# The second passes turn the query with GpSimd's help, batch 0's state update moves to PSUM, and an FFN norm moves to the end

## The chip, the cores and the metric

One Trainium2 chip, one core of it. The metric is device microseconds of one execution of the program. Five engines matter here: PE (TensorE) with its weight loads (PEld), DVE (VectorE), ACT (ScalarE), POOL (GpSimd) and SP (SyncE), which issues all DMAs of this kernel. Everything is float32.

## The reference, cut to what matters

Two sequences (batches) of 2048 tokens and 256 channels go through an attention-like layer with a recurrent state, and then through an FFN that uses two experts of eight. The recurrence is this, for each of 32 heads of 16 values:

```python
def step(Sc, inp):
    a11, a12, bt, k, v = inp
    S0, S1 = (Sc[..., 0], Sc[..., 1])
    r0 = a11[..., None] * S0 + a12[..., None] * S1
    r1 = -a12[..., None] * S0 + a11[..., None] * S1
    Sr = jnp.stack([r0, r1], -1)
    err = v - jnp.sum(k * Sr, -1)
    Sn = Sr + bt[..., None, None] * err[..., None] * k
    return (Sn, Sn)
...
y = jnp.sum(Q * Y, -1).reshape(b, s, DI)
```

So each state value has two components that are rotated, decayed, read with the key `k`, corrected, and read with the query `Q`. Around it:

```python
x = x + _layernorm(_L0_attn_ref(_layernorm(x, axis=-1), ...), axis=-1)
x = x + _layernorm(_L0_ffn_ref(_layernorm(x, axis=-1), ...), axis=-1)
```

The FFN takes the mean of a sequence, chooses two experts by it, and adds `b2` (weighted) at its end, before the last layernorm.

## The kernel before, in words

A sequence is cut into 128 chunks of 16 tokens. A chunk lies on one of the 128 partitions, so one instruction handles token `j` of all chunks at once, with 512 values by 2 components along the free dimension. A rotating frame is used: key and query are rotated, the state is only decayed.

For each batch the order is: norms, convolution and head coefficients; `pass_1`; `chunk_scan`; `pass_2`; group norm, gates, output projection, norms (`gates_and_norms`); router (`choose`). Batch 1 follows batch 0, and batch 0's FFN (64 units, `experts`) is woven into batch 1's instructions on PE and ACT: so many units behind each step, by the table `UNITS`. Batch 1's FFN stands alone at the end.

`pass_1` goes through the 16 tokens of a chunk from the last to the first and builds, for each chunk, a 2x2 matrix (`PSt[:, :, 0:2]`, 2048 values on each partition) and an offset (`PSt[:, :, 2]`). One step on DVE is: `X` = matrix times key (L1230), the value product (L1203), two products that rotate the next key out of PSUM (L1186, L1188), the sum `g` of X's halves (L1236), the sum of the rotated key (L1195), `X` = g times key (L1240), `Z` = g times value (L1244), and the subtraction matrix -= X (L1246). GpSimd adds Z to the offset (L854). It waits for `x_ready` of the next step, so that it runs while DVE does L1203, L1186 and L1188, which each read one operand from PSUM. PE makes the key (L428, 8 matmul instructions of 512 columns) into a PSUM bank that ACT fills with the bias first (L661), and turns `u` (L420, 4 instructions of 128 columns).

`chunk_scan` joins the chunks. PE turns the starts into PSUM (L460), DVE copies them (L1328), and `pass_2` goes through the 16 tokens from first to last. A step on DVE is: two products that decay the state to `sr` (L1337, L1338), `Y` = key times sr (L1342), the sum of Y's halves (L1346), value minus it (L1351), `Y` = key times error (L1355), the new state (L1357), the value product from PSUM (L1312). In between stands the output of the token before: two products of the state with the query's rotation (L1316, twice), their sum (L1320), and the product with the query from PSUM (L1325), written over the key. On PE a step is, in this order in its instruction stream: turn `u` of the next token (L420), the query (L486, 16 instructions of 512 columns), and turning the output of the token two back (L471, 16 instructions of 128 columns), which ACT copies out (L734). `u` has two PSUM banks, so that turning token j+1 waits until DVE's value product of token j-1 is done. In steps 6, 10 and 14 DVE also takes group statistics of four tokens (L1372, four instructions), and those of the last four at the end.

```python
for j in range(L):
    if j + 1 < L:
        token_u(b, L + j + 1, j + 1)      # waits: ut_used >= 2*L*b + i - 1
    if j >= 2:
        pe.wait_ge(kq_used, 2 * L * b + L + j - 1)
```

Batch 0's FFN ends in batch 1 after `chunk_scan` begins. Its last ten units run on PE beside the scan, and then `expert_norm(0)` on DVE adds b2, takes statistics, and adds x1 (L1507 to L1524, with 16 ACT instructions L819), ahead of `pass_2(1)`. PE waits for the FFN's eviction (`f_used`) and then begins the queries. `last_norm` does the same for batch 1, in four blocks inside the last FFN, each after 16 units (L1483 to L1501), and ACT takes a root for each (`block_root`).

Of the kernel before, what the change touches and what calls it, by code (L numbers as in the profile page):

```python
# [15 lines left out]
F32 = mybir.dt.float32  # L16
# [15 lines left out]
KR1, KR2, WR = 3, 5, 4  # L32
# [7 lines left out]
def build(nc, x, wv, wz, wk, wq, wsm, wo, cols, bk_row, bsm_row, dtc_row, rope, ident_d, group_d,  # L40
          wr, w1, b1, w2, b2, out):
    with ExitStack() as ctx:
# [19 lines left out]
        group = sb("group", [P, P])  # L62
        onerow = sb("onerow", [1, P])
# [6 lines left out]
        x1_d = nc.dram_tensor("x1_d", (P, L, DM), F32).ap()  # L70
        ps = ctx.enter_context(nc.psum_tensor("ps", [P, 8, 512], F32))
# [8 lines left out]
        def k2_slot(j):  # L80
            return (0, 2, 1, 3, 4)[j % KR2]
# [3 lines left out]

        y_tok = kz[:, 5120:13312].rearrange("p (j n) -> p j n", j=L)
        hid = kz[:, 3072:5120]
        x2T = kz[:, 5120:9216].rearrange("p (k t) -> p k t", k=KM)
        x1_back = kz[:, 5120:9216].rearrange("p (j d) -> p j d", j=L)
# [11 lines left out]
        x_c = uT[:, L * DM:2 * L * DM].rearrange("p (j d) -> p j d", j=L)  # L101
        x_re = coef[:, 0:L * DM].rearrange("p (j d) -> p j d", j=L)
# [60 lines left out]
        fin_ln = sem("fin_ln")  # L163
        fn_ready = sem("fn_ready")
        x1_stored = sem("x1_stored")
        x1_loaded = sem("x1_loaded")
        k_ready = sem("k_ready")
        x_ready = sem("x_ready")
# [29 lines left out]
        start_used = sem("start_used")  # L198
        yt_ready = sem("yt_ready")
# [39 lines left out]
        def k_bank(b, i):  # L239
            return 2 if b == 0 and i % 2 else 0  # L240

        def u_bank(b, i):
            return (2 if b > 0 and i < L else 4) + i % 2
# [18 lines left out]
        def _(sp):  # L262
# [57 lines left out]
            for b in range(B):  # L320
# [21 lines left out]
                if b > 0:  # L342
                    load_pairs(b - 1, chosen, pairs_for(UNITS[L]), NF // 2)
                    sp.wait_ge(h_ready, b * NF)
                    sp.wait_ge(x1_stored, 16 * b)
                    sp.dma_start(x1_back, x1_d[:]).then_inc(x1_loaded, 16)
                    sp.wait_ge(d_done, b * NF)
                for j in range(3, L):
                    if b > 0 and j == 5:
                        sp.wait_ge(out_ready, b)  # L350
                        sp.dma_start(out[b - 1].rearrange("(c j) d -> c j d", j=L), x1_back).then_inc(out_stored, 16)
# [4 lines left out]
                    if j >= 5:  # L356
                        sp.wait_ge(yt_ready, b * L + j - 4)
# [3 lines left out]
                sp.wait_ge(kq_used, 2 * L * b + 2 * L)  # L361
# [3 lines left out]
            load_pairs(B - 1, chosen, 0, NF // 2)  # L365
# [8 lines left out]
        def _(pe):  # L374
# [38 lines left out]
            def token_u(b, i, j):  # L413
# [3 lines left out]
                if i == L:  # L417
                    pe.wait_ge(mt_ready, b * 2 + 2)
                for g in range(KI):
                    t = tr(ps[:, u_bank(b, i), g * P:(g + 1) * P], uT3[:, g, j * P:(j + 1) * P], ident[:])  # L420
# [10 lines left out]

            def keys(b):
                for i in range(L):
                    if i > 0:
                        token_u(b, i, L - 1 - i)
                        key(b, i)
                    elif b > 0:
                        experts(b - 1, 0, UNITS[0])
# [24 lines left out]
            def turn_y(b, j):  # L463
                pe.wait_ge(kq_used, 2 * L * b + L + j + 1)
# [4 lines left out]
                for g in range(KI):  # L469
                    for i in range(2):  # L470
                        t = mm(ps[:, 6 + j % 2, g * P:(g + 1) * P], k2(j)[:, i, g * P:(g + 1) * P], ident[:],  # L471
# [3 lines left out]
            def queries(b):  # L475
# [3 lines left out]
                for j in range(L):  # L479
# [11 lines left out]
                    if j >= 2:  # L491
                        turn_y(b, j - 2)
                for c in range(2):
                    turn_y(b, L - 2 + c)
                    gate_tile(b, 2 * c)
                    gate_tile(b, 2 * c + 1)

# [109 lines left out]
            for b in range(B):  # L607
# [5 lines left out]
                if b > 0:  # L613
                    token_u(b, 0, L - 1)
                pe.wait_ge(sm_done, b * L + L)
                if b == 0:
                    token_u(b, 0, L - 1)
# [13 lines left out]
        def _(act):  # L631
# [22 lines left out]
            def key_bias(b, i):  # L654
                ahead = 2 if b == 0 else 1
                if i >= ahead:
                    act.wait_ge(kq_used, 2 * L * b + i + 1 - ahead)
# [5 lines left out]
            def values_and_u(b):  # L663
# [18 lines left out]
                if b == 0:  # L682
                    key_bias(b, 1)
# [36 lines left out]
            def passes(b):  # L720
# [7 lines left out]
                if b > 0:  # L728
                    experts(b - 1, UNITS[L], NF)
                    last_root(b - 1)  # L730
                    act.wait_ge(out_stored, 16 * b)
                for j in range(L):
# [5 lines left out]
                    if j == 6:  # L738
                        act.wait_ge(xl_loaded, b * 16 + 16)
                        for q in range(L):  # L740
# [5 lines left out]
            def silu(b, i):  # L746
                act.wait_ge(z_ready, b * NV + i + 1)
                if i == 2:
                    act.wait_ge(kq_used, 2 * L * b + 2 * L)
# [28 lines left out]
            def experts(b, first, last):  # L778
# [8 lines left out]
                for i in range(first, last):  # L787
# [26 lines left out]
            def last_root(b):  # L814
                act.wait_ge(fin_vec, b + 1)
                af(t1, mv[:, :, 1], ACT.Sqrt, bias=eps5).then_inc(fin_act, 1)
                act.wait_ge(fin_ln, b + 1)
                for j in range(L):
                    af(r_tok[:, j], r_tok[:, j], ACT.Identity, scale=rs2[:, j:j + 1], bias=nb[:, j:j + 1]  # L819
                       ).then_inc(fn_ready, 1)  # L820
# [4 lines left out]
            for b in range(B):  # L825
# [11 lines left out]
                else:  # L837
                    for i in range(2, L):
# [7 lines left out]
        def _(pool):  # L846
            Z = tmp[:, 3072:4096].rearrange("p (a n) -> p a n", a=2)
            for b in range(B):
                for i in range(1, L - 1):
                    pool.wait_ge(z1_ready, b * (L - 1) + i)  # L850
                    pool.wait_ge(x_ready, b * (L - 1) + i + 1)
                    if i >= 2:
                        pool.wait_ge(sum_ready, b * (L - 2) + i - 1)
                    nc.gpsimd.tensor_tensor(PSt[:, :, 2], PSt[:, :, 2], Z, ALU.add).then_inc(sum_ready, 1)  # L854

        @block.vector
        def _(dve):
# [313 lines left out]
            def pass_1(b):  # L1172
# [24 lines left out]
                def value(i):  # L1197
# [3 lines left out]
                    if i >= 3:  # L1201
                        dve.wait_ge(z1_ready, b * (L - 1) + i - 2)
                    tt(by_head(vs[i % 2], 0), by_head(ps[:, u_bank(b, i), :], 0), wide(cf[:, CVS, L - 1 - i]), MUL).then_inc(ut_used, 1)  # L1203

                rotate(0, 0)
# [3 lines left out]
                rotate(1, 0)  # L1209
                k = k1(0)  # L1210
                dve.wait_ge(k_ready, b * L + 1)
                at["x"] = mark(tt(X, k.unsqueeze(2).to_broadcast([P, 2, 2, DI]),
                                  k.unsqueeze(1).to_broadcast([P, 2, 2, DI]), MUL))
                rotate(1, 1)
                value(1)
                after(at["x"])
# [384 lines left out]
```

## Time and profile before

| what | value |
|---|---|
| time, median of 3 runs | 1646.98 us (1646.07 to 1648.22) |
| the profiled execution: its own time | 1647.95 us |
| its span in the profile | 1645.5 us |
| PE busy | 1257.3 us, 76% |
| DVE busy | 1279.7 us, 78% |
| ACT busy | 431.7 us, 26% |
| POOL busy | 68.0 us, 4% |
| mean granted PE clock | 0.887 of full |

The stages by DVE's instructions, in us from the start of the span: `pass_1(0)` 162 to 369, `chunk_scan(0)` to 416, `pass_2(0)` 418 to 613, then norms and router to about 700; `pass_1(1)` about 855 to 1054, `chunk_scan(1)` to 1101.5, `expert_norm(0)` to 1123.2, `pass_2(1)` to 1317; the last FFN 1410 to 1645.

A busy time is the sum of an engine's instruction durations. A row of the timeline gives the start, the duration, the engine and line, and in brackets the idle time in front with what ended it. DVE's instructions overlap a little at their ends, so the distance from start to start is less than the duration. The granted clock is that of PE alone: 1.0 is 2.4 GHz, 0.5 is 1.2 GHz.

### The profile page before, as it was taken

How to read it: one execution, taken by the hardware profiler on the slowest of the kernel's cores; microseconds unless marked ns; L12 is line 12 of the kernel's file. 1: busy time of each engine (PE TensorE's matmuls, PEld its weight loads, DVE VectorE, ACT ScalarE, POOL GpSimd, SP SyncE). 2: the span in 40 equal slices, each digit the busy share in tenths (PEclk: the TensorE clock that was granted, in tenths of full speed). 3: DMA queues.
4: the chain of work that ended last, by engine and by line, in shares of the span. 5: the costliest groups of instructions: out<-in, count | busy, mean ns of one | idle time of the engine just before them, and what ended most of it. 6: DMA issues, size and time to landing. Idle time of an engine off the chain costs nothing. (4 is left out here: it accounts for less than half of the span.)

```text
span 1645.5 us, 12367 instructions
## 1 busy us (share of the span) xinstructions
PE 1257.3 (76%) x4124; PEld 737.1 (45%) x4124; DVE 1279.7 (78%) x1995; ACT 431.7 (26%) x660; POOL 68.0 (4%) x32
## 2 busy tenths in 40 slices
PE   3970555503788888589599999897878886899997
PEld 1540222202344445345356666563444453566665
DVE  4899999998999985779989999899999948000111
ACT  2442000000002015245443322232020143333332
POOL 0000111110000000000001111100000000000000
PEclk9995766756799999779799999998999998999999
DMA  4000101003011120210022232223111100222221
GB/s 154 1 7 0 51 39 47 29 0 128 13 51 39 39 91 17 103 58 7 0 90 90 90 104 76 102 76 129 51 52 39 37 16 1 96 77 77 77 70 72
DMA packets 51677, 94.35 MB, mean 57 GB/s; under 512 B 4640, under 2 KB 39840, under 8 KB 50720
## 3 DMA queue, kind: packets, MB, share of 16 engines
q1 hardware_dynamic: 51616, 93.58, 16.3%
q8 instruction: 33, 0.54, 0.1%
q14 instruction: 28, 0.23, 0.0%
HBM read 73.64 MB, written 19.92 MB: 57 GB/s over the span
## 5 line engine op out<-in xcount | busy, mean ns | idle before, releaser
L486 PE MATMUL ps<-wshare,uT 128*128 128x512 f32 x512 | 247.6, 640 | 54.3 <-DVE kz L1325 54.2
L593 PE MATMUL ps<-kz 128*128 128x256 f32 x1024 | 243.8, 381 | 15.0 <-ACT kz L799 13.3
L579 PE MATMUL ps<-kz 128*128 128x512 f32 x512 | 245.6, 603 | 5.7 <-DMA kz<-in_w 3.2
L593 PEld LDWEIGHTS ps<-kz 128*128 128x128 f32 x1024 | 195.3, 191 | 97.7 <-issue 61.0
L486 PEld LDWEIGHTS ps<-wshare,uT 128*128 128x128 f32 x512 | 102.4, 205 | 179.8 <-issue 119.8
L428 PE MATMUL ps<-wshare,xnT 128*128 128x512 f32 x256 | 147.0, 728 | 29.1 <-ACT ps L661 29.1
L799 ACT ACTIVATE kz<-ps,small 128x512 f32<-128x512 f32 x128 | 87.6, 686 | 307.5 <-PE ps L579 307.3
L1483 DVE TENSOR_TENSOR kz<-ps,b_s 128x256 f32<-128x256 f32 x16 | 6.3, 413 | 180.7 <-PE ps L593 180.7
L579 PEld LDWEIGHTS ps<-kz 128*128 128x128 f32 x512 | 99.1, 194 | 84.0 <-issue 75.6
L420 PE MATMUL ps<-ident,uT 128*128 128x128 f32 x256 | 44.4, 304 | 97.5 <-DVE work L1203 59.4
L734 ACT ACTIVATE kz<-ps 128x512 f32<-128x512 f32 x32 | 19.1, 597 | 371.2 <-PE ps L471 371.2
L854 POOL TENSOR_TENSOR work<-work 128x1024 f32<-128x1024 f32 x28 | 67.8, 2421 | 979.6 <-DVE work L1230 979.6
L428 PEld LDWEIGHTS ps<-wshare,xnT 128*128 128x128 f32 x256 | 58.3, 239 | 98.0 <-issue 64.7
L409 PE MATMUL ps<-wshare,uT 128*128 128x352 f32 x256 | 81.6, 476 | 11.2 <-DVE coef L979 11.2
L420 PEld LDWEIGHTS ps<-ident,uT 128*128 128x128 f32 x256 | 33.2, 155 | 114.9 <-DVE work L1203 65.5
L661 ACT ACTIVATE ps<-bk_s 128x1024 f32<-128x1024 f32 x32 | 32.8, 1027 | 181.1 <-DVE wshare L1188 180.9
L1316 DVE TENSOR_TENSOR work<-work,coef 128x1024 f32<-128x1024 f32 x64 | 77.8, 1218 | 0.1
L471 PEld LDWEIGHTS ps<-ident,kz 128*128 128x128 f32 x512 | 64.5, 198 | 23.7 <-issue 13.9
L1240 DVE TENSOR_TENSOR work<-work,kz 128x2048 f32<-128x2048 f32 x30 | 72.6, 2420 | 0.1
L471 PE MATMUL ps<-ident,kz 128*128 128x128 f32 x512 | 65.3, 283 | 8.6 <-DVE kz L1325 8.6
L531 PE MATMUL ps<-wo_s,work 128*128 128x256 f32 x256 | 61.1, 400 | 12.3 <-DVE work L871 12.3
L1230 DVE TENSOR_TENSOR work<-work,kz 128x2048 f32<-128x2048 f32 x30 | 68.8, 2292 | 1.2
(253 smaller groups left out, 1835.0 us busy)
## 6 DMA issues: line engine op xcount, KB each, us to landing
kz<-in_w SPq DMA_DIRECT2D x128, 256.0 KB, 2.9
kap_d<-kz SPq DMA_DIRECT2D x26, 512.0 KB, 2.7
kz<-kap_d SPq DMA_DIRECT2D x26, 512.0 KB, 3.3
uT<-in_x SPq DMA_DIRECT2D x8, 512.0 KB, 5.4
wshare<-in_wq SPq DMA_DIRECT2D x2, 2048.0 KB, 7.8
kz<-in_x SPq DMA_DIRECT2D x2, 2048.0 KB, 12.8
coef<-in_x SPq DMA_DIRECT2D x2, 2048.0 KB, 7.8
wshare<-in_wk SPq DMA_DIRECT2D x2, 1024.0 KB, 11.2
```

The source lines that it names most:

```text
L409: t = mm(ps[:, 4 + j % 4, 0:NSM * H], uT3[:, k, j * P:(j + 1) * P], wsm_s[:, k, :], start=(k == 0), stop=(k == KI - 1))
L420: t = tr(ps[:, u_bank(b, i), g * P:(g + 1) * P], uT3[:, g, j * P:(j + 1) * P], ident[:])
L428: t = mm(ps[:, k_bank(b, i) + c, :], xnT[:, k, j * P:(j + 1) * P], wk_s[:, k, c, :], start=False, stop=(k == KM - 1), skip_group_check=True)
L471: t = mm(ps[:, 6 + j % 2, g * P:(g + 1) * P], k2(j)[:, i, g * P:(g + 1) * P], ident[:], start=(i == 0), stop=(i == 1))
L486: t = mm(ps[:, 2 * (j % 2) + c, :], uT3[:, k, j * P:(j + 1) * P], wq_s[:, k, c, :], start=(k == 0), stop=(k == KI - 1))
L579: t = mm(ps[:, 4 + i % 2, :], w1_r[r][:, k, (f % 2) * P:(f % 2 + 1) * P], x2T[:, k, n * 512:(n + 1) * 512], start=(k == 0), stop=(k == KM ...
L593: t = mm(ps[:, 6 + q // 2, (q % 2) * DM:(q % 2 + 1) * DM], hbuf(i)[:, q * P:(q + 1) * P], w2_r[r][:, f % 2, :], start=(f == 0 and q % 2 == ...
L799: af(hbuf(i), ps[:, 4 + i % 2, :], ACT.Gelu, bias=b1_s[:, f // FT, f % FT:f % FT + 1]).then_inc(h_done, 1)
L854: nc.gpsimd.tensor_tensor(PSt[:, :, 2], PSt[:, :, 2], Z, ALU.add).then_inc(sum_ready, 1)
L1230: tt(X, PSt[:, :, 0:2], kb, MUL).then_inc(x_ready, 1)
L1240: at["x"] = mark(tt(X, g.unsqueeze(2).to_broadcast([P, 2, 2, DI]), kb, MUL))
L1316: at["o"] = mark(tt(by_head(X[:, i], 1), by_head(st, 1), wide(cf[:, H_ + 2 * i:H_ + 2 * i + 2, j]), MUL))
```

## The change

Three parts.

1. `pass_2`, both batches: the query is rotated, not the state. Two products of the query in PSUM with the coefficients (`turn`) go to scratch (`q_parts`); GpSimd adds the halves of each, in two instructions of 512 (`turned_ready`), into a buffer `qb`; one product on DVE with the state (`product`) is the output. `turn(j + 1)` stands behind `Y` of step j. DVE's sum L1320 is gone. GpSimd waits, for token j, for `turn(j)`, for `Y` of step j (`ym_ready`), and for PE's turning of token j-2 (`yt_ready`), since `qb` has two buffers. PE turns outputs three tokens back, not two. The key ring has 3 slots, not 5, and a slot is loaded when `k2_used` says that its key was read. Group statistics of step 14 stand behind the loop.
2. `pass_1(0)`: the matrix lies in PSUM banks 4 to 7. DVE reads it there, and in place of L1246 PE adds minus X to it with a matmul with minus the identity (`update`, 8 instructions of 512 columns each step, in two halves). L1240 is two instructions of 1024. The products that rotate the next key stand behind Z. The key has one PSUM pair, not two. GpSimd no longer waits for `x_ready`. Only the last step subtracts on DVE. Batch 1's `pass_1` is as before, but for the order of a few instructions at its start.
3. Batch 0's FFN norm: its result goes to DRAM (`f_d`, 2 MB, and `b2_d`) in batch 1, and comes back, with x1 (2 MB), in the last FFN. There DVE does the norm (`first_norm`) ahead of `last_norm`'s blocks; ACT takes the root behind the activation of unit 8. The 16 ACT instructions L819 are gone, their work is on DVE.

```diff
-KR1, KR2, WR = 3, 5, 4
+KR1, KR2, WR = 3, 3, 4
...
+            def update(i):
+                X = tmp[:, 0:2048].rearrange("p (a i n) -> p a i n", a=2, i=2)
+                for a in range(2):
+                    pe.wait_ge(upd_ready, 2 * i + a + 1)
+                    for c in range(2):
+                        t = mm(ps[:, 4 + 2 * a + c, :], ident[:] if i == 0 else nident[:], X[:, a, c],
+                               start=(i == 0), stop=True, skip_group_check=True)
+                t.then_inc(state_ready, 1)
...
             def turn_y(b, j):
-                pe.wait_ge(kq_used, 2 * L * b + L + j + 1)
+                pe.wait_ge(yp_ready, b * L + j + 1)
...
-                    if j >= 2:
-                        turn_y(b, j - 2)
+                    if j >= 3:
+                        turn_y(b, j - 3)
...
+                if b > 0:
+                    pool.wait_ge(d_done, b * NF)
+                for j in range(L):
+                    pool.wait_ge(kq_used, 2 * L * b + L + j + 1)
+                    pool.wait_ge(ym_ready, b * L + j + 1)
+                    if j >= 2:
+                        pool.wait_ge(yt_ready, b * L + j - 1)
+                    for i in range(2):
+                        w = q_parts(j)[i]
+                        t = nc.gpsimd.tensor_tensor(qb(j)[:, i], w[:, 0:512], w[:, 512:1024], ALU.add)
+                    t.then_inc(turned_ready, 1)
...
+                def turn(j):
                     dve.wait_ge(kq_ready, 2 * L * b + L + j + 1)
+                    if j >= 2:
+                        dve.wait_ge(turned_ready, b * L + j - 1)
+                    q = by_head(ps[:, 2 * (j % 2):2 * (j % 2) + 2, :], 1)
+                    for i in range(2):
+                        w = by_head(q_parts(j)[i].rearrange("p (a n) -> p a n", a=2), 1)
+                        t = tt(w, q, wide(cf[:, H_ + i:H_ + i + 3:2, j]), MUL)
+                    t.then_inc(kq_used, 1)
+
+                def product(j):
+                    dve.wait_ge(turned_ready, b * L + j + 1)
+                    tt(qb(j), qb(j), st, MUL).then_inc(yp_ready, 1)
...
+                    tt(Y, k, sr, MUL).then_inc(ym_ready, 1)
+                    if j + 1 < L:
+                        turn(j + 1)
+                    dve.wait_ge(ym_ready, b * L + j + 1)
+                    at["e"] = mark(tt(Y[:, 0], Y[:, 0], Y[:, 1], ADD))
+                    if j + 1 < L:
+                        value(j + 1)
```

In `pass_1(0)` a step reads now:

```diff
+                    if b == 0:
+                        M = ps[:, 4:8, :].rearrange("p (a c) n -> p a c n", a=2)
+                        dve.wait_ge(state_ready, i)
...
+                    if b == 0 and more:
+                        for a in range(2):
+                            tt(X[:, a], g[:, a].unsqueeze(1).to_broadcast([P, 2, DI]), k, MUL).then_inc(upd_ready, 1)
...
+                    product(i, g)
+                    if b == 0 and more:
+                        rotate(i + 1, 0)
+                        rotate(i + 1, 1)
+                        rotated(i + 1)
```

And in the last FFN, on SP's queue and on ACT:

```diff
-            load_pairs(B - 1, chosen, 0, NF // 2)
+            load_pairs(B - 1, chosen, 0, WR)
+            sp.wait_ge(f_stored, 16)
+            sp.dma_start(f_back, f_d[:]).then_inc(f_loaded, 16)
+            sp.wait_ge(b2_stored, 16)
+            sp.dma_start(b2_back, b2_d.to_broadcast([P, DM])).then_inc(b2_loaded, 16)
+            sp.wait_ge(x1_stored, 16)
+            sp.dma_start(x1_back, x1_d[:]).then_inc(x1_loaded, 16)
+            load_pairs(B - 1, chosen, WR, 14)
+            sp.wait_ge(out_ready, 1)
+            sp.dma_start(out[0].rearrange("(c j) d -> c j d", j=L), x1_back).then_inc(out_stored, 16)
+            load_pairs(B - 1, chosen, 14, NF // 2)
...
+                    if i == 8 and b == B - 1:
+                        first_root()
```

## Rows read from the trace of the kernel before

**Rows 1.** Busy time by stage: us, PE, PEld, DVE, ACT, POOL busy (instructions), PE clock, DMA share, GB/s

```profile
170.00:368.00 198.00, 87.58 (x158) 36.54 (x156) 197.34 (x140) 13.36 (x13) 33.85 (x14) 0.67 0.08 32
418.00:612.00 194.00, 160.75 (x568) 89.89 (x568) 188.82 (x208) 20.76 (x36) 0.00 (x0) 0.91 0.12 39
1123.00:1316.00 193.00, 159.29 (x567) 88.51 (x568) 188.86 (x209) 20.76 (x36) 0.00 (x0) 0.94 0.17 59
```

**Rows 2.** Timeline of one step of `pass_1(0)`: start, us, engine, line, output and inputs

```profile
278.80 2.29 DVE L1230 TENSOR_TENSOR work<-work,kz 128x2048 f32<-128x2048 f32 x1
281.01 0.68 DVE L1203 TENSOR_TENSOR work<-ps,coef 128x512 f32<-128x512 f32 x1
...
285.07 6.68 PE L428 MATMUL ps<-wshare,xnT 128*128 128x512 f32 x8 [2.21 <-ACT ps L661]
286.13 2.29 DVE L1240 TENSOR_TENSOR work<-work,kz 128x2048 f32<-128x2048 f32 x1
...
291.79 2.29 DVE L1230 TENSOR_TENSOR work<-work,kz 128x2048 f32<-128x2048 f32 x1
```

**Rows 3.** Timeline of GpSimd and DVE in the last two steps of `pass_1(0)`

```profile
345.99 0.68 DVE L1203 TENSOR_TENSOR wshare<-ps,coef 128x512 f32<-128x512 f32 x1
346.20 2.34 POOL L854 TENSOR_TENSOR work<-work 128x1024 f32<-128x1024 f32 x1 [10.65 <-DVE work L1230]
...
359.10 1.22 DVE L1236 TENSOR_TENSOR work<-work 128x1024 f32<-128x1024 f32 x1
359.20 3.32 POOL L854 TENSOR_TENSOR work<-work 128x1024 f32<-128x1024 f32 x1 [10.65 <-DVE work L1230]
360.36 4.31 DVE L1240 TENSOR_TENSOR work<-work,kz 128x2048 f32<-128x2048 f32 x1
```

**Rows 4.** Timeline of a step of `pass_2(0)`, PE and DVE

```profile
468.37 7.13 PE L486 MATMUL ps<-wshare,uT 128*128 128x512 f32 x16 [1.72 <-DVE kz L1325]
...
470.62 0.68 DVE L1312 TENSOR_TENSOR work<-ps,coef 128x512 f32<-128x512 f32 x1
471.22 0.68 DVE L1337 TENSOR_TENSOR work<-work,coef 128x512 f32<-128x512 f32 x1
...
475.34 1.95 PE L471 MATMUL ps<-ident,kz 128*128 128x128 f32 x16
...
477.12 0.60 PE L420 MATMUL ps<-ident,uT 128*128 128x128 f32 x4
...
479.30 1.22 DVE L1355 TENSOR_TENSOR work<-kz,work 128x1024 f32<-128x1024 f32 x1
...
480.56 1.23 DVE L1357 TENSOR_TENSOR work<-work 128x1024 f32<-128x1024 f32 x1
481.70 0.68 DVE L1312 TENSOR_TENSOR work<-ps,coef 128x512 f32<-128x512 f32 x1
```

**Rows 5.** Timeline of PE alone: queries after pauses of different length

```profile
420.94 8.67 PE L486 MATMUL ps<-wshare,uT 128*128 128x512 f32 x16
...
504.50 9.63 PE L486 MATMUL ps<-wshare,uT 128*128 128x512 f32 x16 [4.63 <-DVE kz L1325]
...
1209.59 8.66 PE L486 MATMUL ps<-wshare,uT 128*128 128x512 f32 x16 [4.64 <-DVE kz L1325]
```

**Rows 6.** Timeline between `chunk_scan(1)` and `pass_2(1)`

```profile
1101.50 0.35 DVE L1507 TENSOR_SCALAR b_s<-b_s,small 128x256 f32<-128x256 f32 x1
...
1116.47 1.04 PE L460 MATMUL ps<-ident,work 128*128 128x128 f32 x8
...
1123.23 1.22 DVE L1328 COPY work<-ps 128x1024 f32<-128x1024 f32 x1
```

**Rows 7.** Groups by line: busy us, mean ns, idle before

```profile
L1372 DVE BATCH_NORM_STATS2 small<-kz 128x6 f32<-128x512 f32 x32 | 22.2, 692 | 7.4 <-ACT kz L734 6.6
```

**Rows 8.** DMA issues: count, KB each, us to landing

```profile
kz<-in_x SPq DMA_DIRECT2D x2, 2048.0 KB, 12.8
```

**Rows 9.** Timeline of ACT in the last FFN, unit 8

```profile
1439.92 0.69 ACT L799 ACTIVATE kz<-ps,small 128x512 f32<-128x512 f32 x1 [2.15 <-PE ps L579]
```

More of the change, by code:

```diff
@@ L239, in k_bank, with q_parts @@
         def k_bank(b, i):
-            return 2 if b == 0 and i % 2 else 0
+            return 0
         def u_bank(b, i):
-            return (2 if b > 0 and i < L else 4) + i % 2
+            return (2 if i < L else 4) + i % 2
+        def q_parts(j):
+            if j % 2 == 0:
+                return tmp[:, 0:1024], tmp[:, 1024:2048]
+            return work[:, 2048:3072], tmp[:, 2048:3072]
         def hbuf(i):
@@ L436, in keys @@
                         key(b, i)
+                        if b == 0:
+                            update(i - 1)
                     elif b > 0:
@@ L654, in key_bias @@
             def key_bias(b, i):
-                ahead = 2 if b == 0 else 1
-                if i >= ahead:
-                    act.wait_ge(kq_used, 2 * L * b + i + 1 - ahead)
+                if i >= 1:
+                    act.wait_ge(kq_used, 2 * L * b + i)
                 else:
@@ L739, in passes @@
                         act.wait_ge(xl_loaded, b * 16 + 16)
-                        for q in range(L):
+                    if 6 <= j < 14:
+                        for q in range(2 * j - 12, 2 * j - 10):
                             af(r_tok[:, q], r_tok[:, q], ACT.Identity, scale=rs1[:, q:q + 1], bias=nb1[:, q:q + 1]
@@ L812, in block_root, with first_root @@
                 af(t1[:, 4 * n:4 * n + 4], mv[:, 4 * n:4 * n + 4, 1], ACT.Sqrt, bias=eps5).then_inc(fin_act, 1)
-            def last_root(b):
-                act.wait_ge(fin_vec, b + 1)
+            def first_root():
+                act.wait_ge(fin_vec, 1)
                 af(t1, mv[:, :, 1], ACT.Sqrt, bias=eps5).then_inc(fin_act, 1)
[L817 to L820, printed above, removed]
             act.wait_ge(consts_loaded, 16 * 9)
@@ L837, in _ @@
                 else:
-                    for i in range(2, L):
+                    for i in range(1, L):
                         key_bias(b, i)
@@ L1227, in pass_1 @@
                     more = i + 1 < L
-                    after(at["p"])
+                    if b == 0:
+                        M = ps[:, 4:8, :].rearrange("p (a c) n -> p a c n", a=2)
+                        dve.wait_ge(state_ready, i)
+                    else:
+                        M = PSt[:, :, 0:2]
+                        after(at["p"])
                     dve.wait_ge(k_ready, b * L + i + 1)
-                    tt(X, PSt[:, :, 0:2], kb, MUL).then_inc(x_ready, 1)
+                    tt(X, M, kb, MUL).then_inc(x_ready, 1)
                     if more:
                         value(i + 1)
+                    if more and b > 0:
                         rotate(i + 1, 0)
@@ L1451, in choose @@
                 dve.wait_ge(pool_ready, b + 1)
+                if b > 0:
+                    dve.wait_ge(b2_stored, 16 * b)
                 link(v.tensor_reduce(psum1, ps[0:1, 5, 0:L], AX.X, ADD))
@@ L1501, in last_norm, with output_bias @@
                             tt(x1_tok[:, j], r_tok[:, j], x1_tok[:, j], ADD).then_inc(out_ready, 1)
-            def expert_norm(b):
-                x1 = x1_back
+            def output_bias(b):
                 b2c = b2_s[:, 0]
@@ L1540, in _ @@
                 if b > 0:
-                    expert_norm(b - 1)
+                    output_bias(b - 1).then_inc(b2_ready, 1)
                 pass_2(b)
```

229 lines of the change are left out of this document (126 added, 103 removed).

## The prediction

> **What bounds the kernel now.** I read busy time by stage first, to see which engine fills which stage. In `pass_1(0)` DVE is busy 197.3 of 198 us and PE 87.6; in the two second passes DVE is busy 188.8 of 194 and 188.9 of 193, PE 160.8 and 159.3 [rows 1]. DVE sets these stages, but PE has only some 34 us of room in a second pass and 110 in `pass_1(0)`. Then I read the timeline of one step of each pass, for what stands between one start and the next, because the change swaps single instructions there. Last I read the rows of GpSimd, since the change gives it work inside the loop.
>
> **Prices on DVE.** From start to start, 512 elements cost 0.60 us (470.62 to 471.22) and 1024 elements 1.14 (480.56 to 481.70) [rows 4]; 2048 cost 2.21 (278.80 to 281.01) [rows 2]. An instruction that waits for the one right before it costs about 0.12 more: L1355 to L1357 is 1.26 for 1024 [rows 4]. The value products and the rotations already read PSUM at these prices, so the matrix in PSUM costs no more.
>
> **Part 2, pass_1(0).** A step is 12.99 us (278.80 to 291.79) [rows 2]. The new one is X 2.21, value 0.60, g 1.26 (X's second half waits on it at once), two halves of X 2.27, Z 1.14, rotations 1.14 and 1.26, their sum 1.26: 11.14. The saving is 1.85 in each of 14 steps, 25.9 us. In the last step before, GpSimd's addition took 3.32 instead of 2.34, and L1240 4.31 instead of 2.29, because the rotations that used to give GpSimd free time were missing [rows 3]. Now GpSimd starts right behind Z, under the last rotations, and those 2.0 us go too. At the start, rotate(1) stands behind more instructions and a key that PE makes later; I put 0.9 for it. Net -27.0.
>
> Does PE keep up? A query of 16 instructions of 512 columns takes 7.13 us at the full clock [rows 4], so 0.43 each. The 8 of an update need 3.4: from the end of X's first half (1.2 us after its start) to 4.9. DVE needs the matrix 2.27 + 1.14 + 2.40 + 1.26 = 7.1 after that start. With key (3.4) and turning (0.6) PE works 7.5 of 11.1 us. Its pauses are at most about 2.1 us, and the step holds. With the clock at half, PE would need 14.8, and set the step; that is a rival below.
>
> **Part 1, the second passes.** DVE's own step falls from 11.07 us (468.37 to 479.44 on PE, which waits for DVE once a step [rows 4]) to 10.2: one 1024 sum less, and four dependences that are now direct. But the step is no longer DVE's alone. PE may turn u of token j+1 only when value(j-1) is done; the query of token j stands behind that in PE's stream; `turn(j)` needs the query; and value(j) stands behind `turn(j)` on DVE. That is a ring, and it costs: wake-up 0.06, turning and query 0.44 + 7.03, wake-up of DVE 0.10, two products of `turn` 2.27, sum of Y 0.60, value 0.68. Sum 11.2. Before, the query was used more than a step later, and the ring had slack. So DVE waits about 1 us a step, and the sum that was saved buys nothing.
>
> Next, GpSimd. For token j it waits for PE's turning of token j-2, which PE does right after the query of token j+1. L471 ends 1.79 us after the query's end (468.37 + 7.13 = 475.50; 475.34 + 1.95 = 477.29) [rows 4]; GpSimd starts some 0.13 later (359.20, where DVE, which waited for the same instruction, starts at 359.10 [rows 3]), so 1.9 us after the query's end. DVE reaches the sum of Y 2.37 after it (0.10 + 2.27), and that sum reads two operands from SBUF. 
>
> The Trainium skill (SBUF — State Buffer, Who interferes with whom) says the same of a VectorE instruction with two SBUF inputs against a GpSimd one that reads SBUF: the second to start is blocked for the whole of the first. It also gives (GPSIMD Engine Reference, Elementwise) 4497 ns for 2048 elements; an estimate with the 2.34 of this trace is 1.28 for 512, and the step would be 11.91.
>
> **The clock.** PE pauses from the end of L471 until value is done. Before, the pause in front of the query was 1.72 us, with the turning of u ahead of it, and the query took 7.13 [rows 4]. In steps with group statistics it was 4.63, and the query took 9.63 and 8.66: the granted clock had fallen to 1.2 GHz and came back in mid-query [rows 5]. After, the pause is 3.04 + 0.60 + 0.68 + 0.06 - 1.62 = 2.76 us, and then only 0.4 us of turning comes before the query. No row has this length. The bounds are no loss (as after 1.72) and 2.5 (as 504.50). I take 1.6 (8.67 and 8.66 against 7.03) in some 11 of 14 steps, because the pause is 60% longer than one that just holds, and with group statistics it is longer still. That is 18 us a pass.
>
> **Sum of a second pass.** From the copy of the starts to the last statistics: first query 9.5 (it starts cold, 8.67 [rows 5]), 14 steps of 11.88 = 166.3, group statistics in the loop 2.4 (4 x 0.61 each, half of it in DVE's slack), and the tail: from the last `turn` 2.3 + 1.2 + 0.7 + 2.5, then the last step 1.2 + 1.1 + 1.3 + 1.4 + 2.5 and the last product 1.2, then turning, copy and four statistics (692 ns each [rows 7]) 5.6: 21.0. Total 199.2. Before it was 194.7 in batch 0 (418.1 to 612.8 in the profile) and 193.8 in batch 1: +4.5. In batch 1 the first query finds PE warm, 2 us less: +3.4. With the clock +22.5 and +21.4.
>
> **Part 3.** `expert_norm` took DVE from 1101.50 to 1123.23. But the starts are turned only after PE's FFN units and the first query, and that ends at 1117.51 [rows 6]. So batch 1's pass starts at 1117.6, and of 21.7 us only 5.6 are won. In the last FFN DVE has room: until 16 units are done it waits (a unit is 3.4 us). Late could be ACT's root behind unit 8, at 1440.6 [rows 9]: the loads of 2 MB (12.8 us each at worst [rows 8]) are issued at about 1410, statistics need 13 us, so about 1436. Cost 0.5 for two more ACT table loads; if DVE is late, ACT and PE wait, up to 5. What SP's queue holds back, pair 4, is due only 27 us in.
>
> **Total**: -27.0 + 22.5 + 21.4 - 5.6 + 0.5 = +11.8; 1647.95 + 11.8 = 1659.8 for the profiled execution, which lies 1.0 above the median. I say 1660.
>
> **Rivals.**
> - *The clock holds* (other side). The same, without 36 us: -24.2, so 1623. For it: 2.76 is nearer to 1.72 than to 4.63. Against it: in `pass_1(0)` before, where PE paused 2.21 us after a turning, the key of 8 instructions took 6.68 instead of 3.5 [rows 2]. It decides at 0.87 us a step over the 28 steps: below that mean loss the kernel is faster. The Trainium skill (TensorE: Matmul & The Clock Gate, rules for kernel authors) tolerates a pause somewhat longer than 2.76 us between bursts; by that rule it is this rival.
> - *GpSimd does not hold up DVE* (its work falls elsewhere). Step 11.2, pause 2.1, the clock mostly holds: another 9.4 less in each pass, 1604; with a few falls 1618. Against it: [rows 3].
> - *The change does what it says*, step 10.2 in the second passes, 14 less again in each: 1576. Only if the query did not bind, against the 7.13 of [rows 4].
> - *PE is late in pass_1(0) too*, or the root stalls the FFN: 14.8 against 11.1 in all 14 steps is +52; some of them, 1675 to 1710. For it: the clock is 0.67 there now [rows 1]; against it: the pauses shrink to 2.1.
>
> **Chances.** Forecast 0.57 (own range 1648 to 1672), clock holds wholly or in large part 0.20, no hold-up by GpSimd 0.11, as it says 0.04, later still 0.08. The range 1614 to 1672 leaves out the last two and a part of the third. A measurement of this kernel tells 0.2%, 3.3 us, from no change. Faster 0.33; same 0.06, the mix where half of the steps lose clock; slower 0.61.
>
> **What the profile of after would show.** `pass_1(0)` some 27 us shorter, steps of 11.1, no DVE idle before the X product; if it waits for PE there, the second step of the sum is wrong. In the second passes: DVE idle before `turn`, released by PE L486, about 1 us or more a step; the sum of Y's halves at 1.3 instead of 0.69 us, GpSimd rows partly above 1.25; queries of about 8.7 us, a clock under 0.9; steps alternating between 11.9 and 13.5. Queries of 7.1 throughout would mean the first rival, a sum of Y at 0.69 the second, no idle before `turn` the third.

## The result and the profile after

The changed kernel takes 1663.49 us (median of 4, 1661.08 to 1664.17) against 1647.03 (median of 4). The ratio is 1.0097, with a 95% interval of 1.0079 to 1.0114: 16 us slower. The forecast was 1660, by the mechanism that it named. Three executions among all those that follow (2038, 2304 and 2749 us) were slow ones of a kind that any kernel can show, and the medians leave them out.

The stages of the profile after (span 1659.0) stand below, as busy time by stretch: `pass_1(0)`, then the two second passes. The columns are those of [rows 1].

```profile
160.00:340.00 180.00, 125.87 (x296) 53.70 (x296) 176.44 (x147) 15.42 (x15) 32.92 (x14) 0.91 0.09 38
389.00:608.60 219.60, 176.32 (x577) 95.19 (x576) 189.15 (x192) 22.35 (x38) 46.24 (x32) 0.88 0.14 49
1112.00:1332.00 220.00, 177.90 (x575) 95.30 (x573) 190.15 (x192) 22.35 (x38) 46.13 (x32) 0.87 0.14 49
```

In a second pass DVE has as much work as before [rows 1], spread over 26 us more: it is idle for 30 us of 220. The granted clock is 0.88 and 0.87. In `pass_1(0)` PE does 126 us of work instead of 88, the clock rises from 0.67 to 0.91, and DVE is almost as busy as before (98% of the stretch against 99.7%) in a stage that is 26 us shorter.

A step of `pass_2(0)` after, in the timeline (it answers to [rows 4]):

```profile
492.12 2.35 DVE L1412 TENSOR_TENSOR work<-ps,coef 128x1024 f32<-128x1024 f32 x2
493.46 2.94 POOL L900 TENSOR_TENSOR kz<-work 128x512 f32<-128x512 f32 x2 [10.71 <-PE ps L512]
494.39 0.88 DVE L1439 TENSOR_TENSOR work<-work 128x512 f32<-128x512 f32 x1
...
495.93 0.66 PE L450 MATMUL ps<-ident,uT 128*128 128x128 f32 x4 [2.64 <-DVE work L1403]
496.42 8.73 PE L527 MATMUL ps<-wshare,uT 128*128 128x512 f32 x16
...
504.98 1.95 PE L512 MATMUL ps<-ident,kz 128*128 128x128 f32 x16
505.19 2.36 DVE L1412 TENSOR_TENSOR work<-ps,coef 128x1024 f32<-128x1024 f32 x2 [2.12 <-PE ps L527]
507.11 2.94 POOL L900 TENSOR_TENSOR kz<-work 128x512 f32<-128x512 f32 x2 [10.71 <-PE ps L512]
507.46 1.46 DVE L1439 TENSOR_TENSOR work<-work 128x512 f32<-128x512 f32 x1
```

L1412 is `turn`. DVE waits 2.12 us for the query (L527), which took 8.73 instead of 7.03. GpSimd (L900) starts 1.92 us after `turn`, behind the turning of an output (L512), and the sum of Y's halves (L1439) takes 1.46 instead of 0.68 beside it. PE then pauses 2.64 us until the value product (L1403) is done. Over both passes, two answers for one line (durations in ns, minimum/median/maximum) and two rows of the groups by line (busy us, mean ns, idle before):

```profile
L1439 DVE TENSOR_TENSOR work<-work x32: 681/1460/1467, 399.8 to 1319.1; 128x512 f32<-128x512 f32 x32
L1445 DVE TENSOR_TENSOR work<-work x16: 675/1151/1158, 401.0 to 1312.3; 128x512 f32<-128x512 f32 x16
L1412 DVE TENSOR_TENSOR work<-ps,coef 128x1024 f32<-128x1024 f32 x64 | 75.3, 1219 | 55.6 <-PE ps L527 55.6
L527 PE MATMUL ps<-wshare,uT 128*128 128x512 f32 x512 | 269.9, 689 | 0.0
```

Most steps are held up: the median of L1439 is its slow value. 55.6 us of DVE's time go into the wait for the query.

A step of `pass_1(0)` after (it answers to [rows 2]):

```profile
264.60 0.68 DVE L1250 TENSOR_TENSOR work<-ps,coef 128x512 f32<-128x512 f32 x1
...
266.45 2.36 DVE L1326 TENSOR_TENSOR work<-work,kz 128x1024 f32<-128x1024 f32 x2
267.73 5.40 PE L467 MATMUL ps<-work,nident 128*128 128x512 f32 x8 [1.94 <-DVE work L1326]
...
273.63 2.29 DVE L1313 TENSOR_TENSOR work<-ps,kz 128x2048 f32<-128x2048 f32 x1
275.84 0.68 DVE L1250 TENSOR_TENSOR wshare<-ps,coef 128x512 f32<-128x512 f32 x1
```

The step is 11.24 us (264.60 to 275.84), and DVE waits for nobody. Even at 5.40 us the update (L467) ends at 273.13, 0.5 before the product that needs it (L1313, 273.63).

The start of `pass_2(1)` (it answers to [rows 6]), and ACT's root in the last FFN (to [rows 9]):

```profile
1110.81 1.04 PE L501 MATMUL ps<-ident,work 128*128 128x128 f32 x8
1111.88 1.23 DVE L1421 COPY work<-ps 128x1024 f32<-128x1024 f32 x1 [7.49 <-PE ps L501]
```

```profile
1453.72 0.69 ACT L836 ACTIVATE kz<-ps,small 128x512 f32<-128x512 f32 x1 [2.15 <-PE ps L621]
...
1455.72 0.31 ACT L855 ACTIVATE small<-small 128x16 f32<-128x16 f32 x1
...
1456.13 0.25 DVE L1611 RECIPROCAL small<-small 128x16 f32<-128x16 f32 x1 [9.81 <-ACT small L855]
```

From the end of `chunk_scan(1)` (1096.0) to the copy of the starts it is 15.9 us; before it was 21.8. DVE now waits there for PE. In the last FFN DVE waits 9.8 us for ACT's root, and PE's L621 takes 221.3 us from its first start to its last end, as before.

| term (us) | predicted | in the profile |
|---|---|---|
| `pass_1(0)`, first rotation to last addition | -27.0 | 206.1 to 179.9: -26.1 |
| `pass_2(0)`, copy of the starts to last statistics | +22.5 | 194.7 to 219.3: +24.7 |
| `pass_2(1)` | +21.4 | 193.7 to 220.1: +26.4 |
| start of `pass_2(1)` | -5.6 | -5.9 |
| last FFN | +0.5 | 0 |
| sum | +11.8 | +19.1 |

The spans differ by 13.5, the medians by 16.5. The profiled execution was the lowest of the four, and its `pass_1(0)` began 2.7 us earlier than before, ahead of anything on the list. In the six kernels of experiments 1 to 6, with the same code up to there, `pass_2(0)` begins at 391.1 to 393.1 and not at 389.2, so some 2 us or more of the difference belong to that one execution. Two stretches that are not on the list are shorter: from the last statistics of `pass_2(0)` to `pass_1(1)` 227.7 us instead of 229.0, and from those of `pass_2(1)` to the end 326.9 instead of 328.5; in both, the group norm takes 4.1 us instead of 5.2. With them the sum is +16.2, against +16.5 of the medians.

### The profile page after: what moved, and what is told of

Read it like the earlier page. It is cut to its first block and busy times, and to the rows that moved or that the text cites. A ratio compares the mean times of both kernels' runs of the same rounds, so it can differ in the third digit from the quotient of the medians.

```text
span 1659.0 us, 12655 instructions
## 1 busy us (share of the span) xinstructions
PE 1309.5 (79%) x4244; PEld 759.3 (46%) x4244; DVE 1256.0 (76%) x1980; ACT 425.5 (26%) x645; POOL 159.4 (10%) x96
## 5 line engine op out<-in xcount | busy, mean ns | idle before, releaser
L527 PE MATMUL ps<-wshare,uT 128*128 128x512 f32 x512 | 269.9, 689 | 0.0
L621 PE MATMUL ps<-kz 128*128 128x512 f32 x512 | 245.2, 603 | 4.5 <-DVE coef L1026 2.5
L527 PEld LDWEIGHTS ps<-wshare,uT 128*128 128x128 f32 x512 | 111.3, 223 | 136.1 <-issue 136.1
L458 PE MATMUL ps<-wshare,xnT 128*128 128x512 f32 x256 | 118.4, 606 | 56.5 <-ACT ps L699 56.5
L621 PEld LDWEIGHTS ps<-kz 128*128 128x128 f32 x512 | 99.1, 194 | 82.6 <-issue 74.2
L900 POOL TENSOR_TENSOR kz<-work 128x512 f32<-128x512 f32 x64 | 92.4, 1465 | 458.4 <-PE ps L512 259.2
L768 ACT ACTIVATE kz<-ps 128x512 f32<-128x512 f32 x32 | 19.1, 597 | 433.9 <-PE ps L512 433.9
L1412 DVE TENSOR_TENSOR work<-ps,coef 128x1024 f32<-128x1024 f32 x64 | 75.3, 1219 | 55.6 <-PE ps L527 55.6
L458 PEld LDWEIGHTS ps<-wshare,xnT 128*128 128x128 f32 x256 | 47.3, 194 | 106.6 <-ACT ps L699 58.6
L438 PE MATMUL ps<-wshare,uT 128*128 128x352 f32 x256 | 81.3, 475 | 11.2 <-DVE coef L1026 11.2
L467 PE MATMUL ps<-work,nident 128*128 128x512 f32 x112 | 60.3, 688 | 27.2 <-DVE work L1326 27.2
L512 PEld LDWEIGHTS ps<-ident,kz 128*128 128x128 f32 x512 | 65.0, 200 | 27.1 <-DVE kz L1417 14.7
L512 PE MATMUL ps<-ident,kz 128*128 128x128 f32 x512 | 66.4, 285 | 11.0 <-DVE kz L1417 10.9
L573 PE MATMUL ps<-wo_s,work 128*128 128x256 f32 x256 | 61.2, 401 | 12.3 <-DVE work L918 12.3
```

Of the source, the lines that this page charges most:

```text
L438: t = mm(ps[:, 4 + j % 4, 0:NSM * H], uT3[:, k, j * P:(j + 1) * P], wsm_s[:, k, :], start=(k == 0), stop=(k == KI - 1))
L458: t = mm(ps[:, k_bank(b, i) + c, :], xnT[:, k, j * P:(j + 1) * P], wk_s[:, k, c, :], start=False, stop=(k == KM - 1), skip_group_check=True)
L512: t = mm(ps[:, 6 + j % 2, g * P:(g + 1) * P], qb(j)[:, i, g * P:(g + 1) * P], ident[:], start=(i == 0), stop=(i == 1))
L527: t = mm(ps[:, 2 * (j % 2) + c, :], uT3[:, k, j * P:(j + 1) * P], wq_s[:, k, c, :], start=(k == 0), stop=(k == KI - 1))
L573: t = mm(ps[:, 4 + j % 4, 0:DM], y2(n)[:, g, q * P:(q + 1) * P], wo_s[:, g, :], start=(g == 0), stop=(g == KI - 1))
L621: t = mm(ps[:, 4 + i % 2, :], w1_r[r][:, k, (f % 2) * P:(f % 2 + 1) * P], x2T[:, k, n * 512:(n + 1) * 512], start=(k == 0), stop=(k == KM ...
```

## The experiments

All times are medians beside the kernel before on the same chip (1647.68, 1647.54 and 1647.51 us in the three groups: experiments 1 to 4; 5 and the single parts; 6 and parts 2 and 3). The ratio is to it, with its 95% interval.

**1. GpSimd earlier.** PE turns outputs two tokens back.

```diff
-                    if j >= 3:
-                        turn_y(b, j - 3)
+                    if j >= 2:
+                        turn_y(b, j - 2)
...
```

> The changed kernel, but PE turns outputs two tokens back instead of three, so that GpSimd finds its buffer free earlier. Theory (GpSimd's addition meets DVE's sum of Y's halves, which lengthens the ring and PE's pause, and the longer pause costs the clock): GpSimd now starts right behind the product Y, while DVE waits for the query or reads PSUM; the sum of Y's halves takes 0.69 us again instead of 1.46, the difference to the step after it 0.69 instead of 1.15, PE's pause falls from 2.65 to about 2.1 us, and a step of a second pass goes from 13.65 to about 11.2. If the clock holds in all steps, 28 x 2.4 = 67 us less: 1596; if it falls in some, up to 1618. Middle 1604. Rival (GpSimd's place does not matter, the clock alone does): the pause stays above 2 us and queries stay at 8.7, 1655 to 1664.

Measured: 1621.12 (0.984, 0.9822 to 0.9857). The timeline of a step:

```profile
434.59 2.49 POOL L899 TENSOR_TENSOR kz<-work 128x512 f32<-128x512 f32 x2 [8.68 <-DVE work L1434]
435.16 1.95 PE L512 MATMUL ps<-ident,kz 128*128 128x128 f32 x16
435.36 2.35 DVE L1411 TENSOR_TENSOR work<-ps,coef 128x1024 f32<-128x1024 f32 x2 [0.90 <-PE ps L527]
437.63 0.68 DVE L1438 TENSOR_TENSOR work<-work 128x512 f32<-128x512 f32 x1
...
438.97 0.66 PE L450 MATMUL ps<-ident,uT 128*128 128x128 f32 x4 [1.86 <-DVE work L1402]
439.46 7.03 PE L527 MATMUL ps<-wshare,uT 128*128 128x512 f32 x16
...
446.53 2.35 DVE L1411 TENSOR_TENSOR work<-ps,coef 128x1024 f32<-128x1024 f32 x2 [0.90 <-PE ps L527]
```

GpSimd starts while DVE waits and runs on under `turn`, which reads PSUM. The sum is back at 0.68, PE's pause is 1.86, the query takes 7.03, and the step is 11.17 us (435.36 to 446.53): the ring by itself. The total lies 3 us above the expected span, since I had taken 2.4 us from all 28 steps. In each pass four steps hold or follow group statistics; they take 12.97, 13.16, 12.98 and 12.84 us in batch 0, against 14.24, 13.07, 13.45 and 13.98 in the changed kernel: 2.8 less in all, not 9.6 (4.3 less in batch 1). A pass's first full step did not gain either (12.87 in batch 0, as in the changed kernel), and its last gained 1.3.

**2. The pause filled.** Four matmul instructions more in each step; their result is overwritten.

```diff
                         turn_y(b, j - 3)
+                    if 0 < j < L - 1:
+                        pe.wait_ge(kq_used, 2 * L * b + L + j)
+                        for c in range(2):
+                            mm(ps[:, 2 * ((j + 1) % 2) + c, :], uT3[:, 0, j * P:(j + 1) * P], wq_s[:, 0, c, :],
+                               start=True, stop=True)
```

> The changed kernel with work added: behind each turning of an output PE does four more matmul instructions of 512 columns (1.7 us), whose result the next query overwrites. GpSimd's hold-up of DVE stays as it is, only PE's pause is filled: from 2.65 to about 0.9 us. Theory (the pause costs the clock, the clock costs 1.7 us a step): queries take 7.0 to 7.1 us instead of 8.73, steps 11.9 instead of 13.65, 28 x 1.75 = 49 us less at most: 1615 to 1628, with a granted clock above 0.95 in the passes. Rival (the queries are slow for another reason, such as DVE reading PSUM beside them): no gain, 1660 to 1668.

Measured: 1637.10 (0.9937, 0.9919 to 0.9954), with a granted clock of 0.96 in `pass_2(0)` (0.88 without the extra work). The timeline:

```profile
560.86 2.35 DVE L1417 TENSOR_TENSOR work<-ps,coef 128x1024 f32<-128x1024 f32 x2 [0.43 <-PE ps L527]
562.44 1.88 PE L537 MATMUL ps<-wshare,uT 128*128 128x512 f32 x4
562.78 2.95 POOL L905 TENSOR_TENSOR kz<-work 128x512 f32<-128x512 f32 x2 [9.01 <-PE ps L512]
563.13 1.47 DVE L1444 TENSOR_TENSOR work<-work 128x512 f32<-128x512 f32 x1
...
564.16 7.03 PE L527 MATMUL ps<-wshare,uT 128*128 128x512 f32 x16
```

PE does more work and the kernel is 26 us faster. The hold-up stays (1.47), the query takes 7.03, a steady step 11.95. The clock's part of a step is therefore 13.65 - 11.95 = 1.70 us, GpSimd's 11.95 - 11.17 = 0.78. The total missed the expected span by 9. The steps that hold or follow statistics gained next to nothing (14.23, 13.16, 13.45 and 13.17): behind the statistics PE still pauses 2.73 us, and the two queries there take 8.52 and 8.73 in batch 0. The last step of a pass gained nothing either, so that in batch 0 9 of 14 steps had the 1.7.

**3. The ring opened.** PE turns u behind the query.

```diff
                 for j in range(L):
-                    if j + 1 < L:
-                        token_u(b, L + j + 1, j + 1)
...
                         turn_y(b, j - 3)
+                    if j + 1 < L:
+                        token_u(b, L + j + 1, j + 1)
```

> The changed kernel, but in PE's stream the turning of u for token j+1 stands behind the query of token j and the turning of an output, not ahead of the query. The query then no longer stands behind DVE's value product. Theory (the ring through value, u and query sets the step): a step is DVE's own, 10.2 to 10.9 us, DVE no longer waits for the query, and PE's 9.5 us of work leave it a pause of about 1 us, in which the clock holds: 28 x 2.8 to 3.4 less, 1568 to 1586; with GpSimd still meeting the sum of Y's halves, the upper end. Rival (DVE's wait comes from the query's own duration or from its PSUM pair, not from the turning of u): no gain, 1655 to 1664.

Measured: 1594.81 (0.968, 0.9662 to 0.9697). The timeline:

```profile
487.23 2.35 DVE L1412 TENSOR_TENSOR work<-ps,coef 128x1024 f32<-128x1024 f32 x2
487.45 2.50 POOL L900 TENSOR_TENSOR kz<-work 128x512 f32<-128x512 f32 x2 [8.00 <-issue]
489.50 1.00 DVE L1439 TENSOR_TENSOR work<-work 128x512 f32<-128x512 f32 x1
...
497.74 2.34 DVE L1412 TENSOR_TENSOR work<-ps,coef 128x1024 f32<-128x1024 f32 x2
```

DVE no longer waits: the wait for the query is 3.9 us over both passes instead of 55.6, and the step is 10.51. Of that 0.3 is GpSimd's: it now starts just after `turn` and ends at 489.95, and the sum, begun at 489.50, takes 1.00. The mechanism holds; the total is 9 us above the expected span, since the four steps with statistics (two in each pass) take 13.27 to 13.62, where I had counted 10.2 to 10.9.

**4. Both.** Edits 1 and 3 together.

```diff
-                    if j + 1 < L:
-                        token_u(b, L + j + 1, j + 1)
...
-                    if j >= 3:
-                        turn_y(b, j - 3)
+                    if j >= 2:
+                        turn_y(b, j - 2)
+                    if j + 1 < L:
+                        token_u(b, L + j + 1, j + 1)
...
```

> Both edits together: u turned behind the query, and outputs turned two tokens back. Theory: DVE's own step without GpSimd's hold-up, 10.2 to 10.4 us in both second passes: 1568 to 1575, some 5 to 18 us below the kernel with the first edit alone if GpSimd still held up DVE there, equal to it if not. Rival (PE becomes the bound instead, 9.5 us of work plus waits for DVE): steps of 11 or more, 1590 or above.

Measured: 1593.68 (0.9671, 0.965 to 0.9692), the same as experiment 3 within the interval; steps of 10.50, the sum at 1.00. The hold-up that is left comes from GpSimd's start behind Y, not from the turning of outputs. The total missed by 19 us, for two reasons: the four steps with statistics (13.29 to 13.63), some 11 us, and this hold-up of 0.3 in the other steps. It lies where the rival had it, but not by the rival's mechanism, since no steady step is 11 or more.

**5. One exchange on DVE.** In the changed kernel, the value product ahead of the sum.

```diff
+                    if j + 1 < L:
+                        value(j + 1)
                     dve.wait_ge(ym_ready, b * L + j + 1)
                     at["e"] = mark(tt(Y[:, 0], Y[:, 0], Y[:, 1], ADD))
-                    if j + 1 < L:
-                        value(j + 1)
```

> The changed kernel with two neighbouring DVE instructions exchanged: the value product of token j+1 stands ahead of the sum of Y's halves instead of behind it. The value product reads PSUM, and PE's turning of u hangs on it, so the ring loses the 0.60 us of the sum and GpSimd's hold-up of 0.78: 0.06 + 0.44 + 7.03 + 0.10 + 2.27 + 0.68 = 10.6 us, with a pause of PE of about 1.3 us, in which the clock holds. The sum of Y's halves is still held up by GpSimd, but on DVE's own path, which is 10.6 to 11.1. Theory: steps of 10.6 to 11.1 instead of 13.65, 1592 to 1604. Rival (the hold-up only moves to DVE's own path and PE's pause stays long enough for the clock to fall): 1615 or above.

Measured: 1627.14 (0.9877, 0.986 to 0.9893): outside the expected 1592 to 1604. Two steps of the timeline:

```profile
509.45 0.66 PE L450 MATMUL ps<-ident,uT 128*128 128x128 f32 x4 [2.12 <-DVE work L1403]
509.95 8.73 PE L527 MATMUL ps<-wshare,uT 128*128 128x512 f32 x16
...
520.97 2.94 POOL L900 TENSOR_TENSOR kz<-work 128x512 f32<-128x512 f32 x2 [10.97 <-PE ps L512]
520.99 0.68 DVE L1403 TENSOR_TENSOR wshare<-ps,coef 128x512 f32<-128x512 f32 x1
521.59 1.21 DVE L1441 TENSOR_TENSOR work<-work 128x512 f32<-128x512 f32 x1
521.72 0.66 PE L450 MATMUL ps<-ident,uT 128*128 128x128 f32 x4 [1.26 <-DVE wshare L1403]
522.22 7.03 PE L527 MATMUL ps<-wshare,uT 128*128 128x512 f32 x16
522.83 1.64 DVE L1445 TENSOR_TENSOR work<-work 128x512 f32<-128x512 f32 x1
```

The value product is not held up (0.68), and PE's pause falls to 1.26. But both instructions behind it, with two SBUF operands each, now meet GpSimd's two additions: 1.21 and 1.64 instead of 0.68 and 0.69. So the rival was right: the hold-up, up to 1.5 us, moved to DVE's own path, steps without statistics are 10.6 to 12.3, and in some of them the pause is 2.1 and the clock still falls.

**6. The ring opened, and that exchange.** Edits 3 and 5; the "first edit" of the expectation is edit 3.

```diff
-                    if j + 1 < L:
-                        token_u(b, L + j + 1, j + 1)
...
+                    if j + 1 < L:
+                        token_u(b, L + j + 1, j + 1)
...
+                    if j + 1 < L:
+                        value(j + 1)
                     dve.wait_ge(ym_ready, b * L + j + 1)
                     at["e"] = mark(tt(Y[:, 0], Y[:, 0], Y[:, 1], ADD))
-                    if j + 1 < L:
-                        value(j + 1)
```

> The changed kernel with u turned behind the query on PE, and on DVE the value product ahead of the sum of Y's halves. With the first edit alone a step was 10.50 us, and GpSimd's two additions ended 2.7 us after the start of turn, while the sum began 2.27 after it and took 0.98 to 1.00 instead of 0.69. With the value product ahead the sum begins 2.87 after it, behind GpSimd's end. Theory (the rest of the hold-up goes): sum 0.69 us, but the difference now waits for the sum right before it, 0.12 more, so a step of 10.31, 28 x 0.19 = 5 us less than with the first edit alone: 1588 to 1591. Rival (GpSimd's end moves along, or the order of the two does not matter): 1594 to 1597.

Measured: 1588.54 (0.9637, 0.9624 to 0.965), as expected. The timeline:

```profile
487.14 2.35 DVE L1412 TENSOR_TENSOR work<-ps,coef 128x1024 f32<-128x1024 f32 x2
487.36 2.50 POOL L900 TENSOR_TENSOR kz<-work 128x512 f32<-128x512 f32 x2 [7.81 <-issue]
489.41 0.68 DVE L1403 TENSOR_TENSOR wshare<-ps,coef 128x512 f32<-128x512 f32 x1
490.00 0.68 DVE L1441 TENSOR_TENSOR work<-work 128x512 f32<-128x512 f32 x1
...
497.45 2.35 DVE L1412 TENSOR_TENSOR work<-ps,coef 128x1024 f32<-128x1024 f32 x2
```

GpSimd ends at 489.86, under the value product, and the sum starts at 490.00, free. The steps without statistics are 10.30 or 10.31, but for the first of a pass.

**7. The parts by themselves.** Part 1 alone, part 2 alone, part 3 alone, and parts 2 and 3, each on the kernel before. Their cores, cut, are:

```diff
 part 1
-                    at["y"] = mark(tt(Y, k, sr, MUL))
-                    if j >= 1:
-                        turn(j - 1, 1)
+                    tt(Y, k, sr, MUL).then_inc(ym_ready, 1)
+                    if j + 1 < L:
+                        turn(j + 1)
 part 2
                         key(b, i)
+                        if b == 0:
+                            update(i - 1)
 part 3
-                    expert_norm(b - 1)
+                    output_bias(b - 1).then_inc(b2_ready, 1)
```

> The kernel before with part 1 of the change alone (the second passes turn the query). By the trace of the changed kernel its two second passes took 24.7 and 26.4 us longer than before, so 1647 + 51 = 1698. Theory (the parts do not act on one another): 1694 to 1702. Rival (part of the loss comes from another part, such as the state of the clock or the queue in which batch 1's pass begins): 1690 or below.

> The kernel before with part 2 alone (batch 0's state update in PSUM, by PE). The trace of the changed kernel shows 26.1 us less in pass_1(0), and the prediction had 27.0: 1620 to 1622. Rival (what PE does now in that pass costs the clock or a start later on): 1625 or above.

> The kernel before with part 3 alone (batch 0's FFN norm in the last FFN). Batch 1's second pass starts 5.6 to 5.9 us earlier and the last FFN costs nothing: 1641 to 1642. Rival (the norm of 21.7 us on the engine that is busiest is worth what it takes): 1626. Rival (the loads ahead of the weights delay the last FFN): 1645 or above.

> The changed kernel with part 1 undone: the kernel before with parts 2 and 3. Theory (the parts add up: 25.6 and 5.5 us less): 1615 to 1618. Rival (they meet in the same wait): 1620 or above. It is also the measure for part 1: a repaired part 1 is worth its distance to this kernel.

| kernel | us | ratio, 95% interval | against before |
|---|---|---|---|
| part 1 | 1695.99 | 1.0292, 1.0275 to 1.0309 | +48.5 |
| part 2 | 1621.91 | 0.9842, 0.9826 to 0.9859 | -25.6 |
| part 3 | 1641.51 | 0.9966, 0.995 to 0.9982 | -6.0 |
| parts 2 and 3 | 1615.81 | 0.9805, 0.9792 to 0.9819 | -31.7 |

All four came out as the theory had them. The three parts sum to +16.8, the change as a whole to +16.5: they add up. All of the loss is in part 1.

## Why the prediction held, step by step

- **The ring** through value, u, query and `turn` was put at 11.2 us. Experiment 1 shows 11.17, and experiments 3 and 6 show that it sets the step: with u turned elsewhere the wait for the query goes.
- **GpSimd's hold-up** was put at 0.67 (step 11.88). Experiment 2 shows 0.78 (11.95). It starts 1.96 us after the query's end (496.42 + 8.73 = 505.15 to 507.11), where the prediction had 1.9. One addition of GpSimd is half of the 2.49 in experiment 1, as the 1.25 that was taken; the prediction's other estimate, 1.28, comes to 1.26 by its own two figures. The pair of additions also holds up the difference (L1445, 1.15 instead of 0.69), which I had not seen; it lies outside the ring, and in a steady step DVE waits for the query behind it anyway. What the Trainium skill (SBUF — State Buffer, Who interferes with whom) says of a VectorE instruction with two SBUF inputs beside GpSimd agrees with all of it: `turn` and the value product, with an operand in PSUM, keep their 1.22 and 0.68 under GpSimd, the sum and the difference do not.
- **The clock** was put at 1.6 us in 11 of 14 steps. It is 1.70, and nearly all steps have it: of the last 14 queries of a pass, 12 take 8.4 us or more in batch 0 and 13 in batch 1. The pause is 2.64 where 2.76 was predicted; the prediction took off 1.62 for the end of PE's turning although its own reading of it was 1.79, and with that it would have had 2.59. Experiment 2, in which the pause is filled with work, gives the 1.70 back, and so does experiment 1, in which PE has no work added and pauses 1.86: it is the pause that costs. A pause of 2.64 was to be harmless by the Trainium skill's rule (TensorE: Matmul & The Clock Gate, Why this matters for your kernels); here the measurement decides against it.
- **DVE's own step** of 10.2: the rival "the change does what it says" was right about its price. Experiment 6 has 10.31, with one direct dependence more.
- **The sum of a pass** was 217.2 and 215.2; it is 219.3 and 220.1. The step was right; mis-sized are the tail (23.5 from the last `turn` instead of 21.0), and in batch 1 the gain from a warm PE: its first full steps cost 13.9 and 13.8, more than batch 0's 12.9. Most of the tail's excess is GpSimd's hold-up once more, on DVE's own path: in the last step its pair (3.40 us, from 595.74) meets the difference, 1.64 instead of 0.68 (L1445 at 596.37), and the product with the error, 2.18 instead of 1.23 (L1449 at 598.04), together 1.9.
- **Group statistics** cost nothing in the changed kernel (14.24 + 13.07 is two steps of 13.65), since DVE waits anyway; once the ring is open they cost 2.8 a time. My expectations of experiments 1 to 4 all left out such terms by the same step: a saving read from a steady step, multiplied by all steps.
- **Part 2**: -26.1 in the stage, -25.6 alone, against -27.0, with steps of 11.24 for 11.14. That PE keeps up was worked out at the full clock, with the update done 4.9 us after the start of X's first half. Five of the 14 updates behind the first take 5.4 us instead of 3.7 and end 6.7 after it, and DVE needs them at 7.2: the claim held with 0.5 us to spare, which was in part luck. **Part 3**: -5.9 at its place, -6.0 alone, against -5.1; the 21.7 us of `expert_norm` were hidden but for that.

The median lies 3.5 above the forecast, and in part by errors that cancel: the listed terms came out 7.3 higher (7.2 of it in the two passes), the two stretches off the list 2.9 lower, and 1659.8 for the profiled execution would have been 1658.8 for the median, not 1660.

What it would take: experiment 6 keeps all three parts and beats both kernels, 59.0 us below the kernel before and 27.3 below parts 2 and 3 alone. So part 1 is a loss of 48 us or a gain of 27, by the place of the turning of u on PE and of the value product on DVE.

## What to carry to other kernels

Before an instruction is moved, follow the ring through every in-order engine: here what u waited for and what stood behind it on PE decided more than the work saved. A sum given to GpSimd was free here only beside DVE instructions that read one operand from PSUM; beside those with both operands in SBUF each held up the other, so look at what stands beside it. A small delay on the path to PE can count twice, since a longer pause can also lower the clock; and a saving per step must be counted apart for the steps that are not steady.

## What was not expected of the hardware

- More matmul work made the kernel faster: 112 instructions more, which take 52.7 us of PE's time, and 26 us less in all (experiment 2).
- The length of a pause alone does not tell whether the clock falls. In the kernel of experiment 5 two queries stand behind pauses of 2.13 and 2.12 us; the second takes 8.73 us (1.2 GHz at first), the first, at 438.03, runs to 445.06 at the full 2.4 GHz. Behind 3.05 us one took 7.03 and one 8.73. Behind 1.26 none in these steps lost anything. In experiment 1 the pauses of a steady step are all 1.86, and one query (at 1141.78) still took 8.45. In `pass_1(0)` of the changed kernel 14 updates stand behind pauses of 1.94 to 1.96: nine take 3.7 us, five 5.4. Why one falls and its neighbour does not stays open.
- GpSimd and DVE hold up one another: a pair of additions took 2.49 us under `turn` and 2.95 beside the sum (experiments 1 and 2), the sum 0.68 and 1.47.
